# Output bias and rotary product moved to GpSimd, TensorE's attention step reordered (decoder layer, one core)

**Profiler page.** The page is one execution under the profiler, slowest core; times in us unless marked ns, Lnnn a source line. Parts: engine busy times, 40 slices in busy tenths (PEclk is TensorE's granted clock), DMA queues, the critical chain, the costliest instruction groups (busy, mean ns, idle before and its releaser), DMA issues. The chain is left out here.

```text
span 292.2 us, 10292 instructions
## 1 busy us (share of the span) xinstructions
PE 247.6 (85%) x3184; PEld 196.9 (67%) x3200; DVE 204.1 (70%) x775; ACT 182.3 (62%) x532; POOL 156.6 (54%) x193
## 2 busy tenths in 40 slices
PE   5979999999999999999898987757999999999000
PEld 5756766666766767766576764646998999999000
DVE  5477877777777778898898977766896466664061
ACT  2368787878776666858667586545565666666000
POOL 7688644444453133137584564564687655455261
PEclk9999999999999999999999999999999999999755
DMA  6996300000004453332533332012233222220292
GB/s 156 271 345 187 130 1 0 0 0 0 10 16 112 134 151 87 99 81 91 159 108 100 98 98 82 24 50 69 65 97 107 79 67 64 64 63 28 63 254 63
DMA packets 26140, 26.84 MB, mean 92 GB/s; under 512 B 7585, under 2 KB 19541, under 8 KB 26100
## 3 DMA queue, kind: packets, MB, share of 16 engines
q1 hardware_dynamic: 22166, 20.71, 25.4%
q0 software_dynamic: 2304, 3.98, 3.9%
q10 hardware_dynamic: 1630, 1.65, 2.0%
HBM read 19.27 MB, written 7.78 MB: 93 GB/s over the span
## 5 line engine op out<-in xcount | busy, mean ns | idle before, releaser
L1179 POOL DMA_INDIRECT expert_slots<-rows,slot x32 | 32.1, 1004 | 29.2 <-DVE slot L1024 18.6
L1301 POOL DMA_INDIRECT expert_out<-outrow,dest x35 | 34.8, 994 | 22.8 <-DVE weight L1135 14.4
L764 ACT ACTIVATE probs<-shifted 128x448 f32<-128x448 f32 x64 | 36.9, 577 | 15.7 <-DVE shifted L879 15.1
L562 PE MATMUL ps<-early,probs 128*128 128x128 f32 x256 | 40.5, 281 | 2.5 <-ACT probs L764 2.1
L874 DVE TENSOR_REDUCE top<-ps 128x16 f32<-128x896 f32 x32 | 34.9, 1090 | 8.6 <-PE ps L554 8.4
L879 DVE TENSOR_TENSOR shifted<-ps,top 128x448 f32<-128x448 f32 x64 | 39.4, 618 | 2.0 <-DVE top L874 0.2
L848 ACT ACTIVATE hidt<-ps,w_now 128x128 f32<-128x128 f32 x140 | 40.1, 376 | 0.1
L769 ACT COPY pt<-ps 128x512 f32<-128x512 f32 x64 | 37.4, 585 | 3.9 <-PE ps L562 0.8
L726 PE MATMUL ps<-xgt,w_now 128*128 128x128 f32 x280 | 38.0, 279 | 0.7 <-ACT xgt L842 0.4
L1255 POOL TENSOR_TENSOR rstd<-vareps,neghalf 128x1 f32<-128x1 f32 x32 | 17.8, 556 | 37.9 <-DVE vareps L936 36.8
L744 PE MATMUL ps<-w,hidt 128*128 x280 | 37.5, 277 | 0.0
(11 more groups left out here) (181 smaller groups left out, 521.0 us busy)
## 6 DMA issues: line engine op xcount, KB each, us to landing
kbd<-key_blocks SPq DMA_DIRECT2D x16, 448.0 KB, 3.4
w<-in_w SPq DMA_DIRECT2D x1, 2048.0 KB, 9.3
later_rows<-expert_slots SPq DMA_DIRECT2D x25, 65.0 KB, 1.8
context<-in_ctx SPq DMA_DIRECT2D x32, 28.0 KB
key_blocks<-y SPq DMA_DIRECT2D x2, 448.0 KB, 2.9
key_blocks<-qkt SPq DMA_DIRECT2D x32, 28.0 KB
y<-expert_out SPq DMA_DIRECT2D x4, 224.0 KB
y<-expert_out ACTq DMA_DIRECT2D x4, 224.0 KB
```

The source lines that it names most:

```text
L562: last = nc.tensor.transpose(bank(PT_BANK, m * P, (m + 1) * P), probs[:, h, 2 * m:2 * m + 2, :].rearrange("p h k -> p (h k)"), ident)
L764: nc.scalar.activation(probs[:, h, :, 0:SEQ], shifted[:, h, :, :], ACT.Exp).then_inc(s_exp, 1)
L1179: nc.gpsimd.indirect_dma_start(slots, bass.IndirectOffsetOnAxis(ap=slot[:, ring, 2 * n + rank:2 * n + rank + 1], axis=0), rows[:, ring, n, ...
L1301: nc.gpsimd.indirect_dma_start(ybuf, bass.IndirectOffsetOnAxis(ap=dest[:, n:n + 1], axis=0), outrow[:, n, :], None, bounds_check=2 * YROWS ...
```

**Old kernel.**

| what | value |
|---|---|
| median of 3 runs | 295.13 us |
| the profiled execution: its time, its span | 293.89 us, 292.2 us |
| busy share of the span | PE 85%, VectorE 70%, ScalarE 62%, GpSimd 54% |
| 60 to 120 us: busy PE, VectorE, ScalarE, GpSimd | 57.43, 45.20, 43.69, 22.25 us |
| 120 to 180 us: the same | 53.81, 52.78, 41.97, 33.79 us |
| reciprocal (L917) of steps 2, 14, 15, 29 starts at | 22.2, 81.31, 87.06, 169.79 us |
| rotary product on VectorE, 128x512 (L911) | 683 ns |
| matmul of the output bias (L645) | 219 ns |

**Computes.**

```python
x = x + attn(layernorm(x), W_attn, b_attn, W_proj, b_proj)          # y @ W_proj + b_proj
x = x + xattn(layernorm(x), ctx, q_w, q_b, k_w, k_b, ..., o_w, o_b)  # y @ o_w.T + o_b
# in xattn: q = rope(query @ q_w.T + q_b) * d ** -0.5 ; k = rope(ctx @ k_w.T + k_b)
#           the window of 64 covers all 56 positions before each query
x = x + moe(layernorm(x), gate_w, gate_b, w1, b1, w2, b2)            # top 2 of 8, gelu
```

**Modification.** Three things are changed together. The bias matmul behind the projection is gone: `out_bias` holds both output biases on all partitions, and GpSimd adds them to the residual rows ahead of VectorE's sum. On TensorE the transposes of xn and context go to the front of the step, and V goes ahead of the projection; ScalarE's copies of xt and V move accordingly. In the cross-attention ScalarE copies QK from PSUM to `plain`, and GpSimd does the rotary product from there.

```diff
@@ tensor, step(u, r): order before: ot^T, scores, yn^T, probs^T(1), router, xn^T + context^T, projection + bias, PV, QK, V, probs^T(0)
@@ order after:                  ot^T, xn^T + context^T, scores, yn^T, probs^T(1), router, V, projection, PV, QK, probs^T(0)
+                if 0 <= r + 1 < UNITS:
+                    src, wv = ...
+                    if r + 2 < UNITS:
+                        pe.wait_ge(s_xtc, u + 3)
+                        pe.wait_ge(s_set, 10)
+                    ...
+                    last.then_inc(s_v, 1)
                 if 0 <= r - 2 < UNITS:
-                    if r == 2:
-                        pe.wait_ge(s_bias_rows, 3)
                     ...
-                    nc.tensor.matmul(to, yt[:], wx[:, 5, :] if a else wproj, start=True, stop=False)
-                    nc.tensor.matmul(to, onesb[:], bias_rows[:, (1 + a) * DIM:(2 + a) * DIM], start=False, stop=True).then_inc(s_op, 1)
+                    nc.tensor.matmul(to, yt[:], wx[:, 5, :] if a else wproj, start=True, stop=True).then_inc(s_op, 1)
@@
                     if r + 3 > PAIRS:
-                        pe.wait_ge(s_rope, u + (3 - PAIRS))
+                        pe.wait_ge(s_plain, u + (3 - PAIRS))
@@ scalar, step(u, r): plain, xt ahead of yt and the copy of probs^T(1); V's copies ahead of QK's and exp_half(u, 1)
+                if in_b(r + 1) or in_b(r + 2):
+                    act.wait_ge(s_qkv, u + 2)
+                    wait(act, s_rope, u + (2 - PAIRS))
+                    m = slice(0 if in_b(r + 1) else 2, 4 if in_b(r + 2) else 2)
+                    nc.scalar.copy(plain[:, m, :], bank(QKV, m.start * P, m.stop * P).rearrange("p (m t) -> p m t", t=P)).then_inc(s_plain, 1)
@@ vector, step(u, r)
-                if in_b(r + 1) or in_b(r + 2):
-                    ...
-                    nc.vector.tensor_tensor(ropes ..., bank(QKV, ...), rope ..., ALU.mult).then_inc(s_rope, 1)
...
                 if tail:
+                    dve.wait_ge(s_biased, u - 1)
                     dve.wait_ge(s_op, u - 1)
@@ gpsimd
+            def add_bias(u, r):
+                if r == 0:
+                    pool.wait_ge(s_out_bias, 16)
+                pool.wait_ge(s_xn, u + 1)
+                n, old, at = (u, x0, 0) if in_a(r) else (u - PAIRS, x1, DIM)
+                nc.gpsimd.tensor_tensor(old[:, n, :], old[:, n, :], out_bias[:, at:at + DIM], ALU.add).then_inc(s_biased, 1)
+
             def turn(u, r):
                 par = r % 2
+                if r + 2 == PAIRS:
+                    pool.wait_ge(s_late, 16)
+                pool.wait_ge(s_plain, u + (3 - PAIRS))
+                m = slice(0 if in_b(r + 1) else 2, 4 if in_b(r + 2) else 2)
+                wait(pool, s_ropeq, u + (2 - PAIRS))
+                nc.gpsimd.tensor_tensor(
+                    ropes[:, m, :].rearrange("p m (b t) -> p m b t", b=2), plain[:, m, :].rearrange("p m (b t) -> p m b t", b=2),
+                    rope[:, m, :].unsqueeze(2).broadcast_to([P, m.stop - m.start, 2, SPAD]), ALU.mult).then_inc(s_rope, 1)
@@ gpsimd, step(u, r), behind the powers for rstd and the keys
+                if 0 <= r < UNITS:
+                    if r < R_XN:
+                        add_bias(u, r)
+                    elif r % 2 == 0:
+                        add_bias(u, r)
+                        add_bias(u + 1, r + 1)
@@ set-up: brow, bhigh, brest and bias_rows are 128 instead of 384 wide; six small loads become three and one broadcast load
```

More of the change, by code:

```diff
@@ L104, in build @@
         TERMS, LANES = 3, 32
-        brow = sb("brow", [P, 3 * DIM])
+        brow = sb("brow", [P, DIM])
+        out_bias = sb("out_bias", [P, 2 * DIM])
         pick_of = sb("pick_of", [P, 4])
-        bhigh = sb("bhigh", [P, 3 * DIM], BF16)
-        brest = sb("brest", [P, 2, 3 * DIM])
-        bias_rows = sb("bias_rows", [P, 3 * DIM], BF16)
+        bhigh = sb("bhigh", [P, DIM], BF16)
+        brest = sb("brest", [P, 2, DIM])
+        bias_rows = sb("bias_rows", [P, DIM], BF16)
         bias_pick = sb("bias_pick", [P, BANK], BF16)
@@ L126, in build @@
         ropes = sb("ropes", [P, 4, P])
+        plain = sb("plain", [P, 4, P])
         kbd = sb("kbd", [P, 2, 2, HH, SEQ])
@@ L262, in build @@
         s_pick = sem("s_pick")
+        s_plain = sem("s_plain")
+        s_out_bias, s_biased = sem("s_out_bias"), sem("s_biased")
         s_keys, s_spread, s_blank = [sem(f"s_keys{n}") for n in range(2)], [sem(f"s_spread{n}") for n in range(2)], sem("s_blank")
@@ L588, in step @@
                     last.then_inc(s_o, 1)
+                if 0 <= r + 2 < UNITS:
+                    pe.wait_ge(s_xn, u + 3)
+                    wait(pe, s_vbd, u * 2 + 2)
+                    last = nc.tensor.transpose(bank(FRONT, 0, P), xn[:, par, :], ident)
+                    if r + 3 == PAIRS:
+                        pe.wait_ge(s_wx, 16 * 2)
+                    if in_b(r + 3):
+                        n = u + 3 - PAIRS
+                        pe.wait_ge(s_ctx[n % 2], n // 2 * 32 + 32)
+                        last = nc.tensor.transpose(bank(FRONT, P, 2 * P), context[:, n % 2, :], ident)
+                    last.then_inc(s_xt, 1)
+                    if r < 0:
+                        keep_busy(2, ROUTER)
                 if 0 <= r < UNITS:
@@ L623, in step @@
                     last.then_inc(r_lg, 1)
[L624 to L636, removed]
+                if 0 <= r + 1 < UNITS:
+                    src, wv = (xt[:, 1 - par, :], wqkv[:, 2 * DIM:3 * DIM]) if in_a(r + 1) else (xt[:, in_ctx(u + 1), :], wx[:, 4, :])
+                    half_d = DIM // 2
+                    if r + 2 < UNITS:
+                        pe.wait_ge(s_xtc, u + 3)
+                        pe.wait_ge(s_set, 10)
+                    for b in range(2):
+                        at = FRONT * BANK + 2 * P + b * half_d
+                        for h in range(2):
+                            last = nc.tensor.matmul(ps[SPAD * h:SPAD * (h + 1), at:at + half_d], src[:, SPAD * b:SPAD * (b + 1)],
+                                                    wv[:, half_d * h:half_d * (h + 1)], start=True, stop=True)
+                    last.then_inc(s_v, 1)
                 if 0 <= r - 2 < UNITS:
-                    if r == 2:
-                        pe.wait_ge(s_bias_rows, 3)
                     fill(r)
@@ L671, in step @@
                             pe.wait_ge(s_pick, 1)
+                            pe.wait_ge(s_bias_rows, 3)
                         lanes = slice(blocks[0] * P, (blocks[-1] + 1) * P)
@@ L677, in step @@
                     last.then_inc(s_qkv, 1)
[L678 to L686, removed]
                 if -2 <= r < 0:
@@ L755, in _ @@
             for n in range(TERMS):
-                act.dma_start(brow[LANES * n:LANES * n + 4, 0:DIM], io["biases"][:, 2 * DIM:].rearrange("o (m d) -> (o m) d", d=DIM)).then_inc(s_bias, 16)
-                act.dma_start(brow[LANES * n:LANES * n + 1, DIM:], io["biases"][:, 0:2 * DIM]).then_inc(s_bias, 16)
+                act.dma_start(brow[LANES * n:LANES * n + 4, :], io["biases"][:, 2 * DIM:].rearrange("o (m d) -> (o m) d", d=DIM)).then_inc(s_bias, 16)
+            act.dma_start(out_bias[:], io["biases"][:, 0:2 * DIM].partition_broadcast(P)).then_inc(s_out_bias, 16)
             act.wait_ge(s_wself, 16)
@@ L788, in step @@
                         nc.scalar.copy(xt[:, par, :], bank(FRONT, 0, P)).then_inc(s_xtc, 1)
+                if 0 <= r - 2 < UNITS:
+                    act.wait_ge(s_yt, u - 1)
+                    wait(act, s_op, u - 2)
+                    v_bias = cols[:, 2:3] if in_a(r - 2) else cols[:, 3:4]
+                    nc.scalar.activation(yt[:], bank(TAIL, 2 * P, 3 * P), ACT.Identity, bias=v_bias).then_inc(s_ytc, 1)
+                if 0 <= r - 1 < UNITS:
+                    keep_probs(u - 1, 1)
                 if 0 <= r < UNITS:
@@ L794, in step @@
                     nc.scalar.copy(ot[:], bank(OT_BANK, 0, 2 * P)).then_inc(s_otc, 1)
+                if 0 <= r + 1 < UNITS:
+                    if r + 1 == 0:
+                        act.wait_ge(s_pset, 7)
+                    act.wait_ge(s_v, u + 2)
+                    wait(act, s_pv, u)
+                    for h in range(2):
+                        nc.scalar.copy(value_block(1 - par, h), value_bank(h)).then_inc(s_vbd, 1)
                 q = group(u, r, R_XN)
@@ L814, in step @@
                     exp_half(u, 1)
[L815 to L821, removed]
                 if 0 <= r < UNITS:
@@ L1185, in split_biases @@
                 if r == 0:
-                    pool.wait_ge(s_bias, 16 * 2 * TERMS)
+                    pool.wait_ge(s_bias, 16 * TERMS)
                     pool.wait_ge(s_clear, 1)
```

**Outcome.** The edit cost 3.3% of the run time.

The changed kernel takes 305.95 us (median of 4 runs, 302.78 to 309.12) against 295.22 us before (4 runs): a ratio of 1.033, 95% interval 1.024 to 1.042. It is slower, and lies outside the forecast range. The profiled execution is the longest of the four, 309.12 us with a span of 307.3 us; it counts as a slow one and is not in the ratio, which is why the ratio is smaller than the quotient of the two medians (1.036). Its mean granted TensorE clock is 0.917, that of the other three 0.929 to 0.944, that of the profiled run before 0.970. Its losses by the clock are thus larger than the typical ones: the two profiled spans lie 15.1 us apart, the two medians 10.7 us.

The account below looks back on a forecast made before the run. Two self-attention loops of nearly equal length, only one shortened, and GpSimd beside the router were taken as limits. Minus 2.5 us (order), plus 3 (router pairs), minus 0.8 (set-up, last steps) came to nearly nothing: 294.5 us, range 290 to 299.5.

Parts of the forecast that it names:

- the new order as minus 2.5 us: Steps without router work: taking V out of the self-attention loop, less the transpose now ahead of the scores, saves 2.5 us.
- bias set-up and last steps as minus 0.8 us: Shorter bias set-up, and last steps carrying half products, give back under 1 us, entered as minus 0.8.
- The product, counted as plus 3 us: Router pairs: two products and two bias sums add 3.1 us each, exceeding GpSimd's idle time; five full pairs lose 3 us.
- The removed bias matmul "adds little": The removed matmul lies where TensorE waits for ScalarE's copy, so its removal adds little saving.
- The new order saves "2 to 3 us": Some 22 steps without router work each save 0.1 to 0.15 us, 2 to 3 us.
- the second loop: Self-attention: scores, maximum, subtraction, exp closes at nearly the step's length, so moving V saves at most 0.28 us.
- GpSimd's product at "1.1 us": Rotary product over 512 columns on GpSimd, estimated at 1.1 us from 0.73 us for 256 columns and 1.69 for 896.
- the five router pairs: Full pairs with router work: GpSimd becomes the limit, each grows by about 0.6 us, 3 us in all.
- 2.5 us a pair: GpSimd's waits for slots beside the router: 18.6 us over eight pairs, about 2.5 us each, as room for added work.
- the hoped-for way to faster: Router pairs were held by VectorE and GpSimd just fits: about 290 us; faster by over 0.5% given 0.36.
- the way to slower: GpSimd's product takes 1.5 us or more, powers reach VectorE late, router pairs grow 1.5 us: about 300 us; slower 0.36.
- ScalarE's extra copy: Beside the router: ScalarE's added copy, some 0.6 us, fits into its idle time.

**Why the prediction was wrong.**

The prediction was 294.5 us (290 to 299.5), nearly no change; measured were 305.95 us against 295.22, and a ratio of 1.033. The main cause: none of the three parts saves anything on balance. Put into the kernel before by itself, each costs about 1% (rotary product on GpSimd 1.2%, TensorE's order 1.3%, bias on GpSimd 1.0%), and together they cost about what these add up to. The loss comes by two means. In the steps with router work the product on GpSimd holds up VectorE and comes in the way of the router's powers, and the transposes put ahead of the scores delay these. And TensorE is granted half its clock for stretches of the program: its mean clock was 0.917 to 0.944 in the executions of the changed kernel, against 0.945 to 0.970 in those of the kernel before. With TensorE's wait for the router's normalised rows filled by matmuls of no use, the changed kernel took 301.49 us, 1.016 times the kernel before instead of 1.033, at a clock of 0.956 to 0.971; so up to about half of the loss is the clock. The rest is there without it.

- **The failing step: the sum counted the new order as minus 2.5 us, and bias set-up and last steps as minus 0.8 us.** Between the medians of runs measured side by side the order alone cost 3.6 us (298.60 against 295.02) and the bias alone 2.9 us (297.89 against 295.02). The product, counted as plus 3 us, cost 3.6 us by itself (299.92 against 296.35). The three add up to 10.1 us; the whole change cost 10.7 us. So the one cost that was foreseen was about right, and both savings were losses.
- **TensorE's clock was not a term at all, also a failing step.** The prediction counted every wait of TensorE at its own length. In the profiled execution of the changed kernel TensorE waited 2.09 us for the router's rows in one step, and the scores behind it took 1.71 us instead of 0.92; the step lasted 8.59 us against 6.13. The granted clock, 1.00 from 142 to 212 us before, was 0.86 and 0.78 in the two parts of that stretch. The Trainium skill, page "TensorE: Matmul & The Clock Gate", section "What's actually happening", says that this clock follows how busy TensorE has lately been, between 1.2 and 2.4 GHz; the filled wait bears this out. No single wait decides it here: with GpSimd's powers issued ahead of the product, waits of 2.17 and 2.14 us left the clock full.
- **The removed bias matmul "adds little": right as a saving, wrong as a whole.** With the bias alone moved the steps without router work took 82.73 us against 82.71, so its removal saved nothing. But the kernel took 1.010 times as long (1.005 to 1.015): from step 31 on the clock was low, at 0.79 from 182 to 212 us, and at a like mean clock it was still about 2 us slower than the kernel before, for which no trace shows the reason. The kernel before is itself close to this: of its 16 executions in the two series of experiments, those at a mean clock of 0.945 to 0.952 took 295.0 to 298.3 us, and those at 0.964 to 0.970 took 293.7 to 295.3.
- **The new order saves "2 to 3 us" in 22 steps without router work: half right there, and its price elsewhere left out.** The limit by the second loop (scores, maximum, exp) was seen: in the self-attention a step became on average only 0.05 us shorter, and the exp's slack shrank from 0.28 to 0.05 us. In the cross-attention it was 0.26 us a step (5.16 against 5.42). With the order alone, 1.5 us came from steps 4 to 20. What was left out is the price elsewhere: the two transposes in front of the scores lengthen the way from the transposes of ot (the attention's output) to the scores from 0.32 to 0.53 us. In the eleven steps with router work the order alone cost 3.0 us, of which these 0.21 us a step would be 2.3 us, an estimate; that the scores' loop sets the pace there is argued, not shown. And TensorE now waits for xn, the normalised rows of a coming unit, where GpSimd clears `y` (1.34 us in step 4 of the changed kernel).
- **GpSimd's product at "1.1 us", the five router pairs "3 us in all": right in kind, a little small.** The product took 1.27 us, a bias sum 0.45 us as assumed. The idle time that GpSimd had for it was put at 2.5 us a pair; the 18.6 us of the trace before over eight pairs are 2.3 us. With the product alone on GpSimd, steps 20 to 31 took 4.7 us more than in the trace of the kernel before, a part of it at a lower clock (0.96 from 142 to 182 us). The cost is not the sum of busy times: VectorE's small operations in SBUF are held up while GpSimd works, once for 2.01 us instead of 0.17, with the maximum over the scores behind them. One such operation, run eight times, took 5.4 us in all with the product alone on GpSimd and 1.3 us before. Moving work off VectorE thus lengthened VectorE's other work, and the hoped-for way to faster, by VectorE's relief in the pairs, did not show.
- **The power behind the product reaches VectorE late, named as the way to slower (about 300 us): a part, not the cause.** It was seen (0.66 us of waiting for the power, then 2.09 us of TensorE). But with the powers issued ahead of the product the longest wait stayed at 2.2 us and the kernel took 302.36 us, as the sums and the product then slowed VectorE's operations in front of the same rows.
- **ScalarE's extra copy "fits into its idle time": not contradicted.** No run moved it by itself, so its share in the product's 1.2% is open.

What stays open: the split of the product's cost between GpSimd's queue and the held-up VectorE; whether the bias part lowers the clock by the missing matmuls or by a shift of a few tenths of a microsecond, and what it costs besides; and why step 16 is 0.5 us longer than before in the changed kernel, which comes with the new order (0.4 us with the order alone, nothing with the product or the bias alone). The three parts add up to 3.5%, the whole is 3.3%: in total time they do not strengthen each other, within the intervals. In the clock they differ: only the changed kernel and the one with order and bias together (0.939 to 0.941) ran below the range of the kernel before (0.945 to 0.970).

**What to carry to other kernels.**

Where TensorE carries most of the time, write into the sum what a new wait does to its clock: look at the granted clock of the stretch, and at how long TensorE idles there already, before work is taken from it or a wait added, and measure, as the length of one wait did not foretell it here. Work moved from VectorE to GpSimd is not gone from VectorE: with operands of both in SBUF, VectorE's smallest operations can last as long as GpSimd's. And an operation moved to the front of a step is on the path of whatever loop begins there, and now needs its input at the step's worst moment.

**What the runs showed of the hardware.**

- A VectorE `tensor_scalar` on 128x2 fp32 in SBUF took 168 ns alone and 2.00 to 2.01 us when it began with a GpSimd operation of 0.73 us and a second of 1.26 us followed at once: it waited for both, not for one. A 128x128 `tensor_scalar` (336 ns alone) took 1.41 to 2.18 us beside a GpSimd memset of 1.81 us, which only writes.
- The granted clock fell behind a TensorE wait of 2.09 us in a busy stretch, and with the bias moved behind one of 0.89 us, a length that left it at full in the kernel before. Waits of 2.17 and 2.14 us left it at full with the powers issued ahead of the product.
- With 24 bf16 matmuls of 128 columns in the wait, 1.50 us of TensorE, it stayed at full from 142 to 182 us, where it had been 0.86.
